# Per-node work of an aggregation layer moved into its edge sweep, 512 nodes at a time, and the comparison's ramp moved from PSUM to SBUF

## The chip, the cores and the metric

The kernel runs on one core of one Trainium2 chip. The metric is device time in microseconds for one execution; the median of three runs is 9715.68 us (9711.59 to 9721.79).

## What is computed

A graph network with 12,500 nodes (`N`) of 64 features and 212,500 edges sorted by destination. First come three convolution layers, each a sum over the incoming edges, with a residual and a layer norm behind them. Then come two aggregation layers (the part that the change touches), and a second residual and norm. An aggregation layer is, cut to what matters:

```python
m = concat([x[dst], x[src], e]) @ Wp.T + bp               # one message per edge
ssum, cnt = segment_sum(m, dst), segment_sum(ones, dst)
mean, mean_sq = ssum / max(cnt, 1), segment_sum(m * m, dst) / max(cnt, 1)
std = sqrt(max(mean_sq - mean * mean, 0) + 1e-5)
agg = concat([mean, segment_min(m, dst), segment_max(m, dst), std, ssum])
out = concat([x, agg, agg * amp, agg * att]) @ Wo.T + bo  # amp, att: from the degree
out = batch_norm_over_nodes(out @ Wl.T + bl); x = relu(out)
```

## The kernel before, in words

`prepare` (L212) makes tables and folds the weights: `WeightSteps` (L124) multiplies the blocks of `Wo` by `Wl` on TensorE (L175) and copies them to `w.post` (L199). `load_shared` (L2140) brings the tables and weights back to SBUF after the convolutions. Each aggregation layer is then three stages behind each other, with a barrier between them: `pna_pass`, `pna_nodes`, `batch_norm`.

**`pna_pass` (L1575), the sweep over the edges.** 208 groups of 1024 edges, four groups to a turn (`SLOTS` is 4, `TURNS` is 52). The part of a message that depends only on the destination node is not in the sweep; it is added per node later. For group g:

- GpSimd issues eight indirect DMAs (L1663), each of which fetches 128 rows of `q_rows` by indices that stand in SBUF (`idx`), into slot g mod 4 of `data`. Before a group it waits for its indices (`s_idx`) and for the slot to be read (`s_t`). The indices of a slot are written by ScalarE (L1750) behind the split of the group that used the slot last. So GpSimd may run up to four groups ahead of the group that VectorE reads.
- TensorE multiplies the edge features (L1675, `p_feat`). VectorE adds data and `p_feat` (L1778, `make_t`). ScalarE makes the negated and the squared copy (L1746, L1747). TensorE turns the features to rows (L1730, `p_turn`).
- VectorE runs a scan with resets over the turned messages (L1811), which gives running maxima; TensorE turns them back (L1683), and ScalarE copies them (L1755).
- VectorE builds the one-hot matrices `hot` for the next group (L542, `build_hot`): it compares a ramp 0 to 127, broadcast 16 times, with 16 places per partition, each broadcast 128 times. 2048 results per partition. The ramp is `chip.p_ramp`, in PSUM; the places (`chip.ends`) are float32 in SBUF.
- TensorE sums with the one-hots (L1689 for sums, L1694 for maxima) into `part`, and VectorE adds `part` to the window of the node accumulator (L1783, `finish`). `acc2` is [128, 2, 12800] in SBUF: sums and sums of squares in one plane, maxima of the negated and the plain message in the other.

The order on each engine is that of `body` for the four groups of a turn: on VectorE `make_t`, `build_hot`, scan, `finish`; on TensorE `front`, `turn_back`, sums, turn, maxima. SyncE loads `feat` and `reset` for two groups at once. The two inputs of each of VectorE's four operations are these: data in SBUF and `p_feat` in PSUM (L1778); `p_ramp` in PSUM and places in SBUF (L542); `reset` in SBUF and `p_turn` in PSUM (L1811); `acc` in SBUF and `part` in PSUM (L1783).

**`pna_nodes` (L1828), the per-node work.** 25 chunks of 512 nodes, run as a software pipeline with two buffers: `moments` (L1972), the square (L1937), `variance` (L1976, L1979), the root (L1947), `x` turned (L1898, L1932), the node's own message part (L1905, L1926), its products with count and has-edge flag on GpSimd (L1959, L1960), the additions of `stats` (L1984 to L1988), six products with the folded weights (L1915), and `scale` (L1996 to L2004), which writes the result into `acc2`. Six small DMAs per chunk bring `x` and the degree rows.

**`batch_norm` (L2013)** takes mean and variance over all nodes and writes the rows of the next layer.

In a convolution pass (`conv_pass`, L631) there is a comparison of the same form as `build_hot`, at L1134, beside indirect DMAs of GpSimd at L828:

```python
return v.tensor_tensor(hot[:, n % 2], chip.ramp16[:, :].unsqueeze(1).broadcast_to([P, GC, P]),
                       places.unsqueeze(2).broadcast_to([P, GC, P]), ALU.is_equal)
```

There the ramp (float16) and the places (int16) both stand in SBUF. L1284 and L1290 are small operations of the same passes with both inputs in SBUF.

Of the kernel before, what the change touches and what calls it, by code (L numbers as in the profile page):

```python
# [16 lines left out]
I32 = mybir.dt.int32  # L17
# [8 lines left out]
P = 128  # L26
# [81 lines left out]
class PnaWeights:  # L108


    def __init__(self, sb):
        self.edge = sb("w_edge_feat", [G * FE, G, D])
        self.node = sb("w_node", [D + 1, 2 * D])
        self.source = sb("w_source", [D, D])


        self.post = sb("w_post", [P, 3, 3 * D])
        self.post_bias = sb("w_post_bias", [D, 1])
        self.gamma = sb("w_gamma", [D, 1])
        self.beta = sb("w_beta", [D, 1])  # L120
        self.tiles = (self.edge, self.node, self.source, self.post, self.post_bias, self.gamma, self.beta)


class WeightSteps:  # L124
# [3 lines left out]
    def __init__(self, sb, sem, shared, w, layer, weights):  # L128
# [26 lines left out]
        self.loads += [(wo[:, to:18:6, :], theirs[:, of:16:5, :]) for to, of in enumerate((1, 3, 2, 4, 5))]  # L155
# [9 lines left out]
    def tensor(self, pe, ident):  # L165
# [16 lines left out]
    def scalar(self, nc, act, own):  # L182
# [10 lines left out]
        for n, (k, m, rows) in enumerate(self.parts):  # L193
# [4 lines left out]
            else:  # L198
                nc.scalar.copy(to(slice(0, rows)), self.folded(n, slice(0, rows)))  # L199
        for j in range(G):  # L200
            nc.scalar.activation(w.edge[:, j, :], p_e[:, 0:D], ACT.Identity, scale=own[:, j:j + 1])
# [10 lines left out]
def prepare(chip, x_pad, src_cols, dst_pad, dst_cols, heads, col_ends, col_heads, firsts, slot_heads, flags, parts,  # L212
# [11 lines left out]
    with ExitStack() as ctx:  # L224
# [8 lines left out]
        pna_ends = sb("pna_ends", [P, NG + 1, 2 * G])  # L233
# [63 lines left out]
        def _(sp):  # L297
# [26 lines left out]
            count = 32  # L324
# [30 lines left out]
        def _(v):  # L355
# [132 lines left out]

            v.memset(wf[:, 0, 0:1], 1.0)
# [88 lines left out]
def finished_quads(chip, eng, k, body, ready=None):  # L578

    bound = lambda at: eng.value_load(chip.quads[0:1, bass.ds(at, 1)], min_val=0, max_val=QUADS)  # L580
# [994 lines left out]
def pna_pass(chip, w, q_rows, src_cols, ea_blocks, flags):  # L1575
# [8 lines left out]
    with ExitStack() as ctx:  # L1584
# [15 lines left out]
        chip.p_ramp = ps("p_ramp", [P, P])  # L1600
# [14 lines left out]
        s_ramp = sem("s_ramp")  # L1615
# [4 lines left out]
        s_added_x = sem("s_added_x")  # L1620
        block = ctx.enter_context(nc.Block())
        last_k = NG // SLOTS - 1

# [9 lines left out]
        def _(sp):  # L1633
# [14 lines left out]

            for two in range(SLOTS // 2):
# [19 lines left out]
        def _(pe):  # L1669
# [65 lines left out]

            pe.wait_ge(s_ready, 1)
            front(0, 0)
            turns(pe, body)
            sum_stage(NG, SLOTS - 1)

        @block.scalar
        def _(act):
# [14 lines left out]
            def body(k, r, has_next):  # L1757
                i = k * SLOTS + r
                copy_back(i)
                if has_next:  # L1760
                    split(i + 1, (r + 1) % SLOTS)
                    indices(i + SLOTS + 1, (r + 1) % SLOTS)

            for r in range(SLOTS):
                indices(r, r)
            nc.scalar.copy(chip.p_ramp[:, :], chip.ramp[:, :]).then_inc(s_ramp, 1)
            split(0, 0)
            indices(SLOTS, 0)
            turns(act, body)
            copy_back(NG)  # L1770

        @block.vector
        def _(v):
# [29 lines left out]
            def body(k, r, has_next):  # L1803
# [9 lines left out]
                finish(i, (r + 1) % 2)  # L1813

            for n, (s, count) in enumerate(((s_t, SLOTS), (s_bcopy, 1), (s_added_x, 1))):
# [7 lines left out]
            v.wait_ge(s_ramp, 1)  # L1823
            turns(v, body)
            finish(NG, 1)


def pna_nodes(chip, w, x_rows, rows):  # L1828

    nc = chip.nc
    acc = chip.acc2
    low, high = slice(0, D), slice(D, P)
    cnt_row, rden_row, has_row, att_row, amp_row = (rows[n] for n in range(5))
    with ExitStack() as ctx:
        sb, ps, sem = chip.scope(ctx)
        xin = sb("xin", [P, 2, B, D])  # L1840
        xt = sb("xt", [D + 1, 2, CH])
        cnt = sb("cnt", [D, 2, CH])
        rden = sb("rden", [P, 2, CH])
        has = sb("has", [P, 2, CH])
        scales = sb("scales", [P, 2, CH])
        pn = sb("pn", [P, 2, CH])
        mom = sb("mom", [P, 2, CH])
        var = sb("var", [P, 2, CH])
        stat_a = sb("stat_a", [P, 2, CH])
        stat_b = sb("stat_b", [P, 2, CH])  # L1850
        stat_c = sb("stat_c", [P, 2, CH])
        z = sb("z", [D, 2, CH])
        z_sum = sb("z_sum", [D, CH])
        eps = sb("eps", [P, 1])
        p_x = ps("p_x", [D, 2, CH])
        p_p = ps("p_p", [P, 2, CH])
        p_wide = ps("p_wide", [P, 2, CH])
        p_att = ps("p_att", [D, 2, CH])
        s_x = [sem(f"s_x{i}") for i in (0, 1)]
        s_rden = [sem(f"s_rden{i}") for i in (0, 1)]  # L1860
        s_deg = [sem(f"s_deg{i}") for i in (0, 1)]
        s_sc = [sem(f"s_sc{i}") for i in (0, 1)]
        names = "turn xt p pn mom sq dv var sd xc hasp cp stats post zz zsum y eps".split()
        s = {name: sem("s_" + name) for name in names}
        block = ctx.enter_context(nc.Block())

        @block.sync
        def _(sp):
            def load(c, i, n):
                reused(sp, s["turn"], c)  # L1870
                gate(sp)
                sp.dma_start(xin[:, i], rows_of(x_rows, c)).then_inc(s_x[i], 16)
                reused(sp, s["mom"], c)
                gate(sp)
                sp.dma_start(rden[:, i, :], spread(rden_row, c, P)).then_inc(s_rden[i], 16)

            def load_degrees(c, i, n):
                reused(sp, s["stats"], c)
                gate(sp)
                sp.dma_start(cnt[:, i, :], spread(cnt_row, c, D)).then_inc(s_deg[i], 16)  # L1880
                sp.dma_start(has[:, i, :], spread(has_row, c, P)).then_inc(s_deg[i], 16)

            def load_scales(c, i, n):
                reused(sp, s["zz"], c)
                gate(sp)
                sp.dma_start(scales[low, i, :], spread(att_row, c, D)).then_inc(s_sc[i], 16)
                sp.dma_start(scales[high, i, :], spread(amp_row, c, D)).then_inc(s_sc[i], 16)

            pipeline(sp, (0, load), (1, load_degrees), (3, load_scales))

        @block.tensor
        def _(pe):
            def turn(c, i, n):
                pe.wait_ge(s_x[i], n * 16 + 16)
                reused(pe, s["xt"], c)
                gate(pe)
                for b in range(B):
                    t = pe.transpose(p_x[:, i, b * P:(b + 1) * P], xin[:, i, b, :], chip.ident[:, :])  # L1898
                t.then_inc(s["turn"], 1)

            def node_part(c, i, n):
                pe.wait_ge(s["xt"], c + 1)
                reused(pe, s["pn"], c)
                gate(pe)
                pe.matmul(p_p[:, i, :], w.node[:, :], xt[:, i, :], start=True, stop=True).then_inc(s["p"], 1)  # L1905

            def post(c, i, n):
                pe.wait_ge(s["stats"], c + 1)
                pe.wait_ge(s["sd"], c + 1)
                pe.wait_ge(s["xc"], c + 1)  # L1910
                reused(pe, s["y"], c)
                gate(pe)
                for p_out, cols in ((p_wide, slice(0, P)), (p_att, slice(P, P + D))):
                    for m, stat in enumerate((stat_a, stat_b, stat_c)):
                        t = pe.matmul(p_out[:, i, :], w.post[:, m, cols], stat[:, i, :],  # L1915
                                      start=(m == 0), stop=(m == 2))
                t.then_inc(s["post"], 1)

            pipeline(pe, (2, node_part), (1, turn), (4, post))

        @block.scalar
        def _(act):
            def node_part(c, i, n):
                act.wait_ge(s["p"], c + 1)
                reused(act, s["stats"], c)
                nc.scalar.copy(pn[:, i, :], p_p[:, i, :]).then_inc(s["pn"], 1)  # L1926

            def features(c, i, n):
                act.wait_ge(s["turn"], c + 1)
                reused(act, s["xc"], c)  # L1930
                reused(act, s["p"], c)
                nc.scalar.copy(xt[0:D, i, :], p_x[:, i, :]).then_inc(s["xt"], 1)  # L1932

            def squares(c, i, n):
                act.wait_ge(s["mom"], c + 1)
                reused(act, s["sd"], c)
                nc.scalar.activation(var[high, i, :], mom[low, i, :], ACT.Square).then_inc(s["sq"], 1)  # L1937

            def copy_x(c, i, n):
                act.wait_ge(s["xt"], c + 1)  # L1940
                reused(act, s["post"], c)
                nc.scalar.copy(stat_c[high, i, :], xt[0:D, i, :]).then_inc(s["xc"], 1)

            def deviation(c, i, n):
# [345 lines left out]
```

## Time and profile before

| | us |
|---|---|
| median of three runs | 9715.68 |
| the profiled execution's own time | 9711.7 |
| its span, first to last instruction | 9709.8 |
| TensorE busy | 7346.2 (76%) |
| GpSimd busy | 5935.5 (61%) |
| VectorE busy | 4577.2 (47%) |
| ScalarE busy | 2446.2 (25%) |
| mean granted TensorE clock, share of full | 0.863 |

The profile is one execution recorded by the hardware. An engine's busy time leaves out waits and the issuing of instructions, so GpSimd's 61% does not hold the time between one indirect DMA and the next. The convolutions fill the span up to about 4700 us, and the two aggregation layers run from 4844.7 to 9616.3 us with the batch norms between and behind them.

### The profile page before, as it was taken

What the parts mean: (1) busy time and instruction counts of PE and PEld (TensorE: products, weight loads), DVE (VectorE), ACT (ScalarE), POOL (GpSimd) and SP (SyncE); (2) the same over time, 40 slices, a digit from 0 to 9 for tenths busy, and PEclk for the clock granted to TensorE, in tenths of its full rate; (3) what the DMA queues carried; (4) which work ended last, traced back from release to release, by engine and by line L of the source; (5) the groups of instructions that cost most, each with busy time, mean ns of one, the idle gap of its engine ahead of it and who ended that gap; (6) DMA issues with size and microseconds to landing.
All of it is one profiled execution on the core that took longest, in us unless ns stands there. A gap on an engine that the chain in (4) does not pass through costs nothing. (4 is left out here: it accounts for less than half of the span.)

```text
span 9709.8 us, 173890 instructions
## 1 busy us (share of the span) xinstructions
PE 7346.2 (76%) x56184; PEld 6195.3 (64%) x56185; DVE 4577.2 (47%) x5872; ACT 2446.2 (25%) x3986; POOL 5935.5 (61%) x6001
## 2 busy tenths in 40 slices
PE   3787777777888868888677777777777777777775
PEld 2565656556777768888566666666546666666652
DVE  5555555552211121111265555555666555555567
ACT  2454554540000000000122222222232222222223
POOL 2444444436777757777277777777527777777752
PEclk9888988888888889899688888888878888888887
DMA  4444444446666666666522222222232222222223
GB/s 127 149 149 148 161 145 153 148 144 214 243 237 238 229 213 243 249 251 250 135 56 59 60 60 59 59 59 59 78 94 56 61 59 59 59 59 59 59 78 86
DMA packets 565784, 1238.68 MB, mean 128 GB/s; under 512 B 311858, under 2 KB 391833, under 8 KB 536267
## 3 DMA queue, kind: packets, MB, share of 16 engines
q1 hardware_dynamic: 365316, 756.64, 22.5%
q0 software_dynamic: 187232, 233.06, 11.0%
q10 hardware_dynamic: 13160, 248.05, 6.4%
q8 instruction: 36, 0.59, 0.0%
q14 instruction: 40, 0.33, 0.0%
HBM read 955.22 MB, written 282.08 MB: 127 GB/s over the span
## 5 line engine op out<-in xcount | busy, mean ns | idle before, releaser
L828 POOL DMA_INDIRECT data<-h_parts,idx x2508 | 2595.3, 1035 | 2046.6 <-issue 1024.5
L1663 POOL DMA_INDIRECT data<-q_rows,idx x3328 | 3142.6, 944 | 1121.7 <-issue 1012.7
L949 PE MATMUL p_z<-hs,adj 128*128 128x192 bf16 x22638 | 2272.0, 261 | 285.9 <-DMA adj<-counted 153.1
L949 PEld LDWEIGHTS p_z<-hs,adj 128*128 128x128 bf16 x22638 | 2075.6, 105 | 590.8 <-issue 398.5
L1683 PE MATMUL p_back<-ident,run 128*128 128x128 f32 x3344 | 585.5, 333 | 1043.3 <-DVE run L1811 1043.2
L1683 PEld LDWEIGHTS p_back<-ident,run 128*128 128x128 f32 x3344 | 468.2, 171 | 1374.5 <-issue 1374.5
L1778 DVE TENSOR_TENSOR t<-data,p_feat 128x512 f32<-128x512 f32 x416 | 285.5, 687 | 1845.4 <-DMA data<-q_rows,idx 1843.9
L1689 PE MATMUL part<-hot,t 128*128 128x128 f32 x6688 | 1103.6, 335 | 44.5 <-issue 44.5
L1689 PEld LDWEIGHTS part<-hot,t 128*128 128x128 f32 x6688 | 1077.2, 252 | 45.3 <-issue 45.3
L1044 ACT CAST adj<-p_count 128x1012 bf16<-128x1012 f32 x836 | 911.4, 1100 | 605.6 <-PE p_count L938 597.8
L1811 DVE TENSOR_TENSOR_SCAN run<-reset,run,p_turn 128x1024 f32<-128x1024 bf16 x416 | 971.8, 2336 | 12.9 <-PE p_turn L1730 12.4
L542 DVE TENSOR_TENSOR hot<-p_ramp,ends 128x2048 f32<-128x2048 f32 x416 | 949.5, 2282 | 0.0
L1755 ACT COPY back<-p_back 128x1024 f32<-128x1024 f32 x418 | 423.1, 1012 | 1987.1 <-PE p_back L1683 1987.1
L1694 PE MATMUL part<-hot,back 128*128 128x128 f32 x6688 | 815.1, 275 | 0.0
L1694 PEld LDWEIGHTS part<-hot,back 128*128 128x128 f32 x6688 | 779.8, 192 | 0.0
L1230 DVE TENSOR_TENSOR acc<-acc,p_node 64x128 f32 x231 | 64.0, 277 | 1305.0 <-PE p_node L963 1305.0
L1746 ACT ACTIVATE t<-t 128x512 f32<-128x512 f32 x416 | 262.2, 630 | 1270.2 <-DVE t L1778 1270.2
L1208 DVE TENSOR_SCALAR high_hot<-iota,code 128x1078 f16<-128x1078 f16 x838 | 427.9, 522 | 277.5 <-PE p_count L938 274.0
L938 PE MATMUL p_count<-high_hot,low_hot 128*128 128x506 f16 x1672 | 554.4, 417 | 0.0
L1067 ACT COPY zs<-p_z 128x192 f32<-128x192 f32 x231 | 74.0, 320 | 1902.8 <-PE p_z L949 1878.3
L1134 DVE TENSOR_TENSOR hot<-ramp,place 128x1408 bf16<-128x1408 f16 x310 | 502.4, 1621 | 8.3 <-issue 8.1
L1730 PE MATMUL p_turn<-ident,t 128*128 128x128 f32 x3328 | 456.2, 282 | 0.0
(298 smaller groups left out, 7028.5 us busy)
## 6 DMA issues: line engine op xcount, KB each, us to landing
adj<-counted SPq DMA_DIRECT2D x152, 3136.0 KB
counted<-adj ACTq DMA_DIRECT2D x76, 3136.0 KB
reset<-flags SPq DMA_DIRECT2D x208, 512.0 KB
data<-q_rows,idx POOLq DMA_INDIRECT x3328, 2.4
data<-h_parts,idx POOLq DMA_INDIRECT x2508
feat<-in_ea_blocks SPq DMA_DIRECT2D x208, 128.0 KB
ea<-in_ea_cols SPq DMA_DIRECT2D x154, 88.0 KB
rden<-node_rows SPq DMA_DIRECT2D x50, 256.0 KB
```

Source lines behind the costliest of these rows:

```text
L542: return v.tensor_tensor(hot.rearrange("p t j n -> p (t j) n"), chip.p_ramp[:, :].unsqueeze(1).broadcast_to([P, 2 * G, P]), places.unsquee ...
L828: pool.indirect_dma_start(out=data[:, p, j, 0:PARTS], out_offset=None, in_=table[:, :], in_offset=bass.IndirectOffsetOnAxis(ap=idx[:, p, j ...
L938: mm = pe.matmul(p_count[:, m % 2, a, 0:BANK], low_hot[:, q % 2, i, :], high_hot[:, m % 2, a * BANK:(a + 1) * BANK], start=True, stop=True)
L949: mm = pe.matmul(p_z[:, 0:PARTS], adj[:, (q + 1) % 2, hi, :], hs[:, hi, :], start=(hi == 0), stop=(hi == BLOCKS - 1))
L1044: nc.scalar.copy(to, p_count[:, m % 2, :, 0:BANK].rearrange("p a (h w) -> p a h w", w=WIN))\
L1134: return v.tensor_tensor(hot[:, n % 2], chip.ramp16[:, :].unsqueeze(1).broadcast_to([P, GC, P]), places.unsqueeze(2).broadcast_to([P, GC, ...
L1663: pool.indirect_dma_start(out=data[:, r, j, :], out_offset=None, in_=q_rows[:, :], in_offset=bass.IndirectOffsetOnAxis(ap=idx[:, r, j:j + ...
L1683: b = pe.transpose(p_back[:, j * P:(j + 1) * P], run[:, par, j * P:(j + 1) * P], chip.ident[:, :])
L1689: pe.matmul(part[:, x, 0, :], t3[:, slot, j, 1:3, :].rearrange("p b f -> p (b f)"), hot[:, par, 0, j, :], start=(j == 0), stop=(j == G - 1))
L1694: m = pe.matmul(part[:, x, 1, :], back[:, j, :], hot[:, par, 1, j, :], start=(j == 0), stop=(j == G - 1))
L1730: m = pe.transpose(p_turn[:, j * P:(j + 1) * P], t3[:, r, j, 0:2, :].rearrange("p b f -> p (b f)"), chip.ident[:, :])
L1811: v.tensor_tensor_scan(run[:, r % 2, :], reset[:, r, :], p_turn[:, :], run[:, (r + 1) % 2, GE - 1:GE], ALU.add, ALU.max).then_inc(s_run, 1)
```

## The change

The function `pna_nodes` is gone, and its work for 512 nodes ("a quad" of 128-node blocks) is done inside `pna_pass`, once the sweep has passed those nodes. A table `chip.nodes`, made in `prepare` from the first destination node of each turn, says which quads are finished; SyncE, TensorE, ScalarE and VectorE look into it once a turn (after group 0 of the turn, SyncE after its loads) and once after the sweep. GpSimd has no part in it. The work uses the sweep's PSUM tiles (`p_turn`, `p_feat`, `p_back`) with one set of buffers, so it is a serial chain over the engines and TensorE and VectorE don't go on with the sweep until it is through. The additions of `stats` are gone: TensorE adds the node's own part by a fourth folded weight block (`w.post[:, 3]`). `p_ramp` is gone: `build_hot` reads the ramp from SBUF, and the places are int16 in SBUF.

```diff
-        self.post = sb("w_post", [P, 3, 3 * D])
+        self.post = sb("w_post", [P, 4, 3 * D])
...
+        for k in range(3):
+            n = len(self.parts) + k
+            for i, of in enumerate((0, 2, 3)):
+                pe.matmul(self.folded(n, slice(0, D)), self.wo[:, 6 * k + of, :], wl_t[:, :], start=(i == 0), stop=(i == 2))
+            pe.matmul(self.folded(n, slice(D, P)), self.wo[:, 6 * k + 4, :], wl_t[:, :], start=True, stop=True)
...
+            v.memset(pna_quads[:, 0:2], 0)
+            v.tensor_scalar(pna_quads[:, 2:TURNS + 1], rows[:, 0, SLOTS::SLOTS], 9, None, ALU.arith_shift_right)
+            v.memset(pna_quads[:, TURNS + 1:], QUADS)
...
-    return v.tensor_tensor(hot.rearrange("p t j n -> p (t j) n"), chip.p_ramp[:, :].unsqueeze(1).broadcast_to([P, 2 * G, P]),
+    return v.tensor_tensor(hot.rearrange("p t j n -> p (t j) n"), chip.ramp[:, :].unsqueeze(1).broadcast_to([P, 2 * G, P]),
...
-        chip.p_ramp = ps("p_ramp", [P, P])
...
+        p_x, p_own, p_wide, p_att = p_turn[low, 0:CH], p_turn[:, CH:], p_feat[:, 0, :], p_back[low, 0:CH]
...
+        def nodes(eng, k, body, ready=None):
+
+            finished_quads(chip, eng, k - 1, body, ready, chip.nodes)
...
+            def load_nodes(n):
+                sp.wait_ge(s_nodes, n + 1)
...
+                sp.wait_ge(s_loads, n * LOADS + 16)
...
+                sp.dma_start(x_in[:, :, :], rows_of(x_rows, n)).then_inc(s_loads, 16)
+                sp.dma_start(rden[:, :], spread(rden_row, n, P)).then_inc(s_loads, 16)
...
             with sp.Fori(1, TURNS) as k:
                 for two in range(SLOTS // 2):
                     load(k, two, False)
+                nodes(sp, k, load_nodes)
+            nodes(sp, TURNS, load_nodes)
...
+            def of_nodes(n):
+                pe.wait_ge(s_loads, n * LOADS + (LOADS + 16))
+                gate(pe)
+                for b in range(B):
+                    t = pe.transpose(p_x[:, b * P:(b + 1) * P], x_in[:, b, :], chip.ident[:, :])
+                t.then_inc(s_x_turned, 1)
+
+                def post(m, of, start=False, stop=False):
+                    pe.matmul(p_wide, w.post[:, m, 0:P], of, start=start, stop=stop)
+                    return pe.matmul(p_att, w.post[:, m, P:], of, start=start, stop=stop)
+
+                pe.wait_ge(s_moments, n + 1)
...
+                post(1, acc[:, 1, at_nodes(n)], start=True)
+                pe.wait_ge(s_x_t, n + 1)
...
+                pe.matmul(p_own, w.node[:, :], x_t[:, :], start=True, stop=True).then_inc(s_own, 1)
+                pe.wait_ge(s_x_beside, n + 1)
...
+                post(2, acc[:, 0, at_nodes(n)])
+                pe.wait_ge(s_sd, n + 1)
...
+                post(0, moments[:, :])
+                pe.wait_ge(s_own_scaled, n + 1)
...
+                post(3, own[:, :], stop=True).then_inc(s_post, 1)
+                pe.wait_ge(s_nodes, n + 2)
...
+            def turn_of_four(k, r, has_next):
+                body(k, r, has_next)
+                if r == 0:
+                    nodes(pe, k, of_nodes, lambda: scanned(k))
...
+                nc.scalar.copy(x_t[low, :], p_x).then_inc(s_x_t, 1)
...
+                nc.scalar.activation(rden[high, :], moments[low, :], ACT.Square).then_inc(s_squares, 1)
+                nc.scalar.copy(acc[high, 0, at_nodes(n)], p_x).then_inc(s_x_beside, 1)
...
+                nc.scalar.activation(moments[high, :], moments[high, :], ACT.Sqrt, bias=eps[high, 0:1]).then_inc(s_sd, 1)
...
+                v.tensor_tensor(moments[:, :], acc[:, 0, at_nodes(n)], rden[:, :], ALU.mult).then_inc(s_moments, 1)
...
+                v.scalar_tensor_tensor(out=moments[high, :], in0=rden[high, :], scalar=-1.0, in1=moments[high, :],
+                                       op0=ALU.mult, op1=ALU.add).then_inc(s_var, 1)
...
+                v.tensor_scalar(moments[high, :], moments[high, :], 0.0, None, ALU.max).then_inc(s_var, 1)
...
+                v.tensor_tensor(own[:, :], own[:, :], p_own, ALU.mult).then_inc(s_own_scaled, 1)
...
+                v.tensor_tensor(moments[low, :], scales[high, :], p_wide[high, :], ALU.mult)
+                v.tensor_tensor(own[low, :], scales[low, :], p_att, ALU.mult).then_inc(s_z, 1)
...
+                v.tensor_tensor(moments[low, :], moments[low, :], own[low, :], ALU.add).then_inc(s_z, 1)
...
+                v.scalar_tensor_tensor(out=acc[low, 0, at_nodes(n)], in0=p_wide[low, :], scalar=w.post_bias[:, 0:1],
+                                       in1=moments[low, :], op0=ALU.add, op1=ALU.add).then_inc(s_nodes, 1)
...
-def pna_nodes(chip, w, x_rows, rows):
...
-        chip.ends = sb("ends", [P, NG + 1, 2 * G])
+        chip.ends = sb("ends", [P, NG + 1, 2 * G], I16)
...
-            pna_pass(chip, ws[0], q_rows, src_cols, ea_blocks, flags)
-            pna_nodes(chip, ws[0], x1, rows)
+            pna_pass(chip, ws[0], q_rows, src_cols, ea_blocks, flags, x1, rows)
```

## Rows read from the trace of the kernel before

**Rows 1.** Windows: sweep 1, nodes 1, sweep 2, nodes 2; busy us (count) per engine.

```profile
core 0: us, PE busy (x) PEld busy (x) DVE busy (x) ACT busy (x) POOL busy (x), PEclk, DMA share, GB/s
4844.70:6944.60 2099.90, 1549.83 (x10440) 1382.68 (x10440) 1159.97 (x838) 468.29 (x833) 1571.33 (x1664) 0.87 0.24 59
6944.60:7189.90 245.30, 200.36 (x450) 71.80 (x450) 219.23 (x277) 74.56 (x125) 74.43 (x50) 0.87 0.37 107
7267.80:9367.20 2099.40, 1554.40 (x10440) 1387.25 (x10440) 1160.05 (x838) 468.33 (x833) 1571.22 (x1664) 0.87 0.24 59
9367.20:9616.30 249.10, 202.04 (x450) 72.70 (x450) 220.77 (x277) 74.66 (x126) 74.32 (x50) 0.85 0.36 106
```

**Rows 2.** Source line L1663: the sweep's indirect DMAs, their durations, and what ended idle time.

```profile
L1663 POOL DMA_INDIRECT data<-q_rows,idx x3328: 940/945/997, 4844.7 to 9344.7; - x196
...
  issue: 1012.7, 3324
...
DMA to landing us min/median/max: 2.3/2.4/3.3
```

**Rows 3.** Timeline of sweep 1: start us, us, engine, line, operation, tiles.

```profile
4936.62 2.28 DVE L542 TENSOR_TENSOR hot<-p_ramp,ends 128x2048 f32<-128x2048 f32 x1
4937.17 0.95 POOL L1663 DMA_INDIRECT data<-q_rows,idx  x1 [0.31 <-issue]
...
4946.51 2.28 DVE L542 TENSOR_TENSOR hot<-p_ramp,ends 128x2048 f32<-128x2048 f32 x1
4947.16 0.94 POOL L1663 DMA_INDIRECT data<-q_rows,idx  x1 [0.30 <-issue]
...
5506.30 2.28 DVE L542 TENSOR_TENSOR hot<-p_ramp,ends 128x2048 f32<-128x2048 f32 x1
...
5506.64 0.94 POOL L1663 DMA_INDIRECT data<-q_rows,idx  x1 [0.30 <-issue]
```

**Rows 4.** Timeline of sweep 2.

```profile
8308.88 2.28 DVE L542 TENSOR_TENSOR hot<-p_ramp,ends 128x2048 f32<-128x2048 f32 x1
...
8309.38 0.94 POOL L1663 DMA_INDIRECT data<-q_rows,idx  x1 [0.30 <-issue]
```

**Rows 5.** Timeline of a convolution pass, GpSimd and VectorE beside each other.

```profile
3008.52 1.62 DVE L1134 TENSOR_TENSOR hot<-ramp,place 128x1408 bf16<-128x1408 f16 x1 [0.15 <-issue]
3008.76 2.20 POOL L828 DMA_INDIRECT data<-h_parts,idx  x1 [0.30 <-issue]
...
3011.26 0.94 POOL L828 DMA_INDIRECT data<-h_parts,idx  x1 [0.30 <-issue]
```

**Rows 6.** The same pass, a smaller operation with both inputs in SBUF.

```profile
3038.71 0.42 DVE L1290 SCALAR_TENSOR_TENSOR conv<-conv,out 128x256 f32<-128x256 f32 x1
3038.79 1.16 POOL L828 DMA_INDIRECT data<-h_parts,idx  x1 [0.30 <-issue]
```

**Rows 7.** Groups of the page (count, busy us, mean ns) for the convolutions.

```profile
L828 POOL DMA_INDIRECT data<-h_parts,idx x2508 | 2595.3, 1035 | 2046.6 <-issue 1024.5
...
L1134 DVE TENSOR_TENSOR hot<-ramp,place 128x1408 bf16<-128x1408 f16 x310 | 502.4, 1621 | 8.3 <-issue 8.1
```

**Rows 8.** Timeline of both node stages: two matmul instructions at either clock, and VectorE.

```profile
7181.36 0.68 DVE L1997 TENSOR_TENSOR z<-scales,p_att 64x512 f32<-64x512 f32 x1
7181.52 1.02 PE L1915 MATMUL p_wide<-stat_b,w_post 128*128 128x512 f32 x2
...
9562.17 2.04 PE L1915 MATMUL p_wide<-stat_a,w_post 128*128 128x512 f32 x2 [3.52 <-DVE stat_c L1988]
```

**Rows 9.** Timeline: the last scans of sweep 1 and its last addition.

```profile
6917.01 2.33 DVE L1811 TENSOR_TENSOR_SCAN run<-reset,run,p_turn 128x1024 f32<-128x1024 bf16 x1
...
6929.01 2.34 DVE L1811 TENSOR_TENSOR_SCAN run<-reset,run,p_turn 128x1024 f32<-128x1024 bf16 x1
...
6936.90 2.35 DVE L1811 TENSOR_TENSOR_SCAN run<-reset,run,p_turn 128x1024 f32<-128x1024 bf16 x1 [3.04 <-PE p_turn L1730]
...
6944.17 0.42 DVE L1783 TENSOR_TENSOR acc<-acc,part 128x256 f32 x1 [4.61 <-PE part L1694]
```

**Rows 10.** Timeline of the weight folding in prepare, one layer.

```profile
83.79 4.23 PE L175 MATMUL p_fold<-wl_t,wo 64*128 64x64 f32 x18 [0.46 <-ACT embed L187]
```

More of the change, by code:

```diff
@@ L154, in __init__ @@
                       (wo[:, 5, :], theirs[:, 0, :])]
-        self.loads += [(wo[:, to:18:6, :], theirs[:, of:16:5, :]) for to, of in enumerate((1, 3, 2, 4, 5))]
+        self.loads += [(wo[:, to:18:6, :], theirs[:, of:16:5, :]) for to, of in enumerate((1, 4, 2, 3, 5))]
         self.parts = [(k, m, P if m < 2 or k == 0 else D) for k in range(3) for m in range(3)]
@@ L199, in scalar @@
                 nc.scalar.copy(to(slice(0, rows)), self.folded(n, slice(0, rows)))
+        for k in range(3):
+            nc.scalar.copy(w.post[:, 3, k * D:(k + 1) * D], self.folded(len(self.parts) + k, slice(0, P)))
         for j in range(G):
@@ L323, in _ @@
                 sp.dma_start(rows_of_it, tile[:, :, :]).then_inc(s_kept, 16)
-            count = 32
+            sp.dma_start(kept.quads, pna_quads[:, :]).then_inc(s_kept, 16)
+            count = 48
             for layer, w in enumerate(ws):
@@ L575, in repeats, with finished_quads @@
             body(n, eng.snap((before + n).with_bounds(min_val=1, max_val=NGC * most)))
-def finished_quads(chip, eng, k, body, ready=None):
-    bound = lambda at: eng.value_load(chip.quads[0:1, bass.ds(at, 1)], min_val=0, max_val=QUADS)
+def finished_quads(chip, eng, k, body, ready=None, table=None):
+    table = chip.quads if table is None else table
+    bound = lambda at: eng.value_load(table[0:1, bass.ds(at, 1)], min_val=0, max_val=QUADS)
     low, high = bound(k + 1), bound(k + 2)
@@ L1620, in pna_pass @@
         s_added_x = sem("s_added_x")
+        cnt_row, rden_row, has_row, att_row, amp_row = (node_rows[n] for n in range(5))
+        low, high = slice(0, D), slice(D, P)
+        x_in = sb("x_in", [P, B, D])
+        x_t = sb("x_t", [D + 1, CH])
+        rden = sb("rden", [P, CH])
+        own = sb("own", [P, CH])
+        scales = sb("scales", [P, CH])
+        moments = sb("moments", [P, CH])
+        eps = sb("eps", [P, 1])
+        p_x, p_own, p_wide, p_att = p_turn[low, 0:CH], p_turn[:, CH:], p_feat[:, 0, :], p_back[low, 0:CH]
+        s_ones = sem("s_ones")
+        s_loads = sem("s_loads")
+        s_x_turned = sem("s_x_turned")
+        s_x_t = sem("s_x_t")
+        s_x_beside = sem("s_x_beside")
+        s_moments = sem("s_moments")
+        s_squares = sem("s_squares")
+        s_var = sem("s_var")
+        s_sd = sem("s_sd")
+        s_own = sem("s_own")
+        s_own_scaled = sem("s_own_scaled")
+        s_post = sem("s_post")
+        s_z = sem("s_z")
+        s_nodes = sem("s_nodes")
         block = ctx.enter_context(nc.Block())
         last_k = NG // SLOTS - 1
+        LOADS = 6 * 16
+        def nodes(eng, k, body, ready=None):
+            finished_quads(chip, eng, k - 1, body, ready, chip.nodes)
+        at_nodes = lambda n: bass.ds(n * CH, CH)
         def turns(eng, body):
@@ L1822, in _ @@
             make_t(0, 0)
-            v.wait_ge(s_ramp, 1)
             turns(v, body)
             finish(NG, 1)
-def pna_nodes(chip, w, x_rows, rows):
[L1834 to L1944, printed above, removed]
-                act.wait_ge(s["var"], c + 1)
-                reused(act, s["post"], c)
-                nc.scalar.activation(stat_b[high, i, :], var[high, i, :], ACT.Sqrt,
-                                     bias=eps[high, 0:1]).then_inc(s["sd"], 1)
-            act.wait_ge(s["eps"], 1)
-            pipeline(act, (3, copy_x), (2, node_part), (1, features), (3, deviation), (2, squares))
-        @block.gpsimd
-        def _(pool):
-            def scale_node_part(c, i, n):
-                pool.wait_ge(s["pn"], c + 1)
-                pool.wait_ge(s_deg[i], n * 32 + 32)
-                reused(pool, s["post"], c)
-                pool.tensor_tensor(has[:, i, :], has[:, i, :], pn[:, i, :], ALU.mult).then_inc(s["hasp"], 1)
-                pool.tensor_tensor(stat_c[low, i, :], cnt[:, i, :], pn[low, i, :], ALU.mult).then_inc(s["cp"], 1)
-            pipeline(pool, (3, scale_node_part))
-        @block.vector
-        def _(v):
-            span = lambda c: bass.ds(c * CH, CH)
-            def moments(c, i, n):
-                v.wait_ge(s_rden[i], n * 16 + 16)
-                reused(v, s["stats"], c)
-                reused(v, s["sq"], c)
-                v.tensor_tensor(mom[:, i, :], acc[:, 0, span(c)], rden[:, i, :], ALU.mult).then_inc(s["mom"], 1)
-            def variance(c, i, n):
-                v.wait_ge(s["sq"], c + 1)
-                v.scalar_tensor_tensor(out=var[high, i, :], in0=var[high, i, :], scalar=-1.0,
-                                       in1=mom[high, i, :], op0=ALU.mult, op1=ALU.add).then_inc(s["dv"], 1)
-                v.wait_ge(s["dv"], c + 1)
-                v.tensor_scalar(var[high, i, :], var[high, i, :], 0.0, None, ALU.max).then_inc(s["var"], 1)
-            def stats(c, i, n):
-                v.wait_ge(s["hasp"], c + 1)
-                reused(v, s["post"], c)
-                v.tensor_tensor(stat_a[low, i, :], has[low, i, :], mom[low, i, :], ALU.add)
-                v.tensor_tensor(stat_a[high, i, :], has[high, i, :], acc[high, 1, span(c)], ALU.add)
-                v.tensor_tensor(stat_b[low, i, :], acc[low, 1, span(c)], has[low, i, :], ALU.subtract)
-                v.wait_ge(s["cp"], c + 1)
-                v.tensor_tensor(stat_c[low, i, :], stat_c[low, i, :], acc[low, 0, span(c)], ALU.add)\
-                 .then_inc(s["stats"], 1)
-            def scale(c, i, n):
-                v.wait_ge(s["post"], c + 1)
-                v.wait_ge(s_sc[i], n * 32 + 32)
-                if not isinstance(c, int) or c >= 1:
-                    v.wait_ge(s["zsum"], c)
-                v.tensor_tensor(z[:, 0, :], scales[high, i, :], p_wide[high, i, :], ALU.mult)
-                v.tensor_tensor(z[:, 1, :], scales[low, i, :], p_att[:, i, :], ALU.mult).then_inc(s["zz"], 1)
-                v.wait_ge(s["zz"], c + 1)
-                if not isinstance(c, int) or c >= 1:
-                    v.wait_ge(s["y"], c)
-                v.tensor_tensor(z_sum[:, :], z[:, 0, :], z[:, 1, :], ALU.add).then_inc(s["zsum"], 1)
-                v.wait_ge(s["zsum"], c + 1)
-                v.wait_ge(s["stats"], c + 1)
-                v.scalar_tensor_tensor(out=acc[low, 0, span(c)], in0=p_wide[low, i, :],
-                                       scalar=w.post_bias[:, 0:1], in1=z_sum[:, :],
-                                       op0=ALU.add, op1=ALU.add).then_inc(s["y"], 1)
-            v.memset(xt[D:, :, :], 1.0)
-            v.memset(eps[:, :], EPS_STD).then_inc(s["eps"], 1)
-            pipeline(v, (5, scale), (3, variance), (3, stats), (1, moments))
@@ L2013, in batch_norm @@
+            nodes(v, TURNS, of_nodes, lambda: added(TURNS))
 def batch_norm(chip, w, out_rows=None, out_chip=None, next_w=None, q_rows=None):
@@ L2157, in _ @@
                 count += 16
+            sp.dma_start(chip.nodes[:, :], kept.quads).then_inc(s_kept, 16)
+            count += 16
             sp.wait_ge(s_kept, count)
@@ L2165, in __init__ @@
         held = lambda name, shape, dt=F32: nc.dram_tensor(name, shape, dt, kind="Internal").ap()
-        self.ends = held("kept_ends", [P, NG + 1, 2 * G])
+        self.ends = held("kept_ends", [P, NG + 1, 2 * G], I16)
+        self.quads = held("kept_quads", [1, TURNS + 2], I32)
         self.regs = held("kept_regs", [1, 3, NG + 1], I32)
```

60 lines of the change are left out of this document (51 added, 9 removed).

## The prediction

> **What bounds the kernel now.** I cut the span into stages with the view of windows, since the change touches only the aggregation layers. Each layer has a sweep of 2099.9 or 2099.4 us and a node stage of 245.3 or 249.1 us behind it [rows 1]. The reader should see that the node stage is a stage of its own in which TensorE and VectorE do the work and GpSimd hardly any, while in the sweep no engine looks full: TensorE 74%, VectorE 55%, GpSimd 75% busy.
>
> The view by source line says who bounds the sweep. The 3328 indirect DMAs take 945 ns each, never over 997 ns, and 3324 of them follow the one before by nothing but issue, 1012.7 us in all, so 0.30 us each [rows 2]. GpSimd is back to back at 0.945 + 0.305 = 1.25 us, and eight to a group make 10.0 us; 208 groups make 2080 us of the 2100. Whatever holds up GpSimd in the sweep is paid in full. Whatever delays the other engines is free up to a point: GpSimd may be four groups ahead. A group's rows land 2.4 us after its last issue [rows 2], which is 11.15 us after its first, and the slot and its indices are wanted again at 40 us. With the addition and ScalarE's split in between that leaves some 26 us.
>
> **The change part by part.**
>
> *The node stages as stages.* They go: 245.3 + 249.1 = 494.4 us less.
>
> *The quad inside the sweep.* TensorE's chain is the longest: after `moments` four `post` steps of four matmul instructions each and one product of two, eighteen. Two of the wide kind take 1.02 us at the full clock and 2.04 us at half [rows 8], so nine pairs make 9.2 or 18.4 us. VectorE's `moments` ahead and four operations behind, at 0.68 to 0.74 us, add 3.6 us. ScalarE's square and root and VectorE's variance lie beside the second and third step. A quad is so 13 to 22 us, and I take 17, since the node stages ran at a granted clock of 0.87 and 0.85 [rows 1], between the levels of 1.2 and 2.4 GHz, and a serial chain leaves gaps. In a turn VectorE then reaches its next `make_t` about 5.5 + 17 − 11.5 = 11 us late, under the 26 us. What is queued behind it: the next scans, and with them TensorE's turns. TensorE needs 1549.8 / 208 = 7.5 us a group [rows 1], so a lateness of 11 us is worked off in four or five groups, and quads come every 8.5 groups (512 nodes with 17 edges). The table, worked out from the destinations, gives one quad in every second turn, one in turn 51, and one after the sweep. The 23 others per layer cost nothing; GpSimd's queue covers them, and were that cover gone each would cost up to 17 us, 780 in all. Of SyncE's six loads per quad, each waits only for a quad that was done a turn earlier, and the next `feat` and `reset` behind them are wanted a turn later: nothing.
>
> *The last two quads.* The one of turn 51 comes when only three groups and the last stage are left. Two scans that stood 10.0 and 12.0 us apart can close up to the 7.9 us of the last ones [rows 9], so 6 of its 17 us are absorbed and 11 stay. The quad after the sweep stands bare: 17. Its checks and the block's end: 1. Per layer 29, both 58 (with 13 or 22 for a quad: 42 to 78).
>
> *The ramp in SBUF.* `hot` now has both inputs in SBUF. No operation of today's sweep has, and there no indirect DMA was ever longer than 997 ns [rows 2] though `hot` lay beside two at a time. A convolution pass has one of this form, L1134, also ramp against int16 places: it runs from 3008.52 to 3010.14, and the indirect DMA that began at 3008.76 took 2.20 us instead of 0.945, ending at 3010.96, 0.82 us after it; the next began after the usual 0.30 [rows 5]. An undisturbed one would end 0.82 us after a point 0.13 us behind its start. So: at 0.13 us GpSimd reads its indices, and it is held until VectorE's operation ends. L1290, 0.42 us and float32, does the same: it ends at 3039.13, the DMA at 3039.95, again 0.82 later [rows 6]. Over the whole program L828 averages 1035 ns [rows 7], 225 us above 2508 × 0.945, for 310 of L1134 and few others: 0.7 us for each operation of 1.62, with GpSimd running only part of the time.
>
> For `hot` I lay this law over today's phases. The DMA that begins next after `hot` reads at its start + 0.13, and `hot` ends 2.28 after its own start: 4938.90 − 4937.30 = 1.60, 4948.79 − 4947.29 = 1.50, 5508.58 − 5506.77 = 1.81 [rows 3], 8311.16 − 8309.51 = 1.65 [rows 4]; mean 1.64. The phase is no accident, because `hot` follows the landing of a DMA of the same row of starts. Two groups at each sweep's end have no DMA beside them, so 412 × 1.64 = 676 us more. Bounds: reads come every 1.25 us, so an operation of 2.28 covers at least one and holds it for 1.03 to 2.28 us: 424 to 939 us. None of it hides, since GpSimd is the bound.
>
> The Trainium skill, page SBUF — State Buffer, section Who interferes with whom, says that a VectorE instruction with two SBUF inputs contends with a GpSimd instruction that reads SBUF. By that rule, too, this part of the change costs, and the convolution's rows agree (2.20 us for 0.945).
>
> *VectorE's own operations in a quad.* Three have both inputs in SBUF (0.68 us), and the maximum of 0.42 us may count too. One of length L that falls anywhere holds GpSimd for L²/2.5 on average: 3 × 0.19 + 0.07 = 0.64 us, for 48 quads 31 us (0 to 60).
>
> *The rest.* Twelve more matmuls per layer in the weight folding at 4.23 / 18 = 0.24 us are 6 us at most [rows 10], six copies lie beside others, and the table of places is half as large to store and load. Between −3 and +6; I take 0.
>
> **Sum**, against the profiled execution's 9711.7 us (span 9709.8; it lies 4 us under the median of 9715.7): 9711.7 − 494.4 + 58 + 676 + 31 = 9982.3. On the median's footing 9985 us, 2.8% slower. The change takes half a millisecond off and pays it back through GpSimd.
>
> **Rivals.**
>
> *The ramp does not hold GpSimd* (ends on the other side). If a broadcast input from SBUF is read once, or if the wait of L828 came from something else in the convolutions, the sweep stays at 2100 us: 9711.7 − 494.4 + 58 = 9275, between 9250 and 9310. For it: no row shows float32 with a 16-fold broadcast. Against: L1134 has the same broadcasts, and rows 5 and 6 fit one law to 0.01 us. It decides from the point where a hold is under 0.98 us per group: 494.4 − 58 − 31 = 405 us for 412 groups. In the same section the Trainium skill says that an earlier probe did not see `tensor_tensor` stall DMAs, inferring that descriptor generation needs the write interface. That reading would give this rival's time; the 2.20 us speak against it. Chance 0.07.
>
> *The cover runs out.* A sweep at half clock all through needs 7.5 × 0.87 / 0.5 = 13 us a group on TensorE. If a quad is 22 us and TensorE stays slow behind it, lateness passes 26 us, by some 7 us for each of 46 quads: 320 more, about 10300. Against: the product at half clock stands behind 3.52 us of idling [rows 8], and a TensorE that is late doesn't idle. Chance 0.03.
>
> *The table doesn't work as said* and all 25 quads run after the sweep: 24 × 21 us per layer more, about 10990. The destinations speak against it. Chance 0.01.
>
> **How the numbers follow.** My forecast has a chance of 0.87; its own 80% is 9860 to 10090, from a hold of 1.35 to 1.9 us per group and the ends of the quads' terms. The range needs no other case: 9850 to 10100. No change that this measurement can tell is within 0.2%, 19 us. At the lowest bound of the hold (424 us) and of the last quads (42) the sum would be 9714, so a small part lies there: faster 0.08, same 0.02, slower 0.90.
>
> **What would show it.** In the changed profile: L1663 at a mean of about 0.945 + 1.64/8 = 1.15 us, with one of eight at 2.2 to 3.0 us, each ending 0.82 us after `hot`; each sweep about 2480 us from first DMA to the norm; GpSimd still ended by issue alone; TensorE's share of the sweep lower per group; one quad per two turns of 13 to 22 us. I am wrong if L1663 keeps its maximum under 1.0 us, if `hot` is the one that gets longer, or if GpSimd shows waits for `s_t` or the indices.

## The result, and the profile after

The changed kernel takes 9904.3 us (median of 8 runs, 9896.7 to 9910.8), against 9710.2 us for the kernel before (8 runs): a ratio of 1.0198, with a 95% interval from 1.0187 to 1.0209. It is slower by 2.0%; 9985 had been forecast, with a range of 9850 to 10100.

The first view to read is again the windows by stage: both sweeps, from the first indirect DMA to the last addition, and what follows each up to the batch norm. Columns are as in [rows 1].

```profile
core 0: us, PE busy (x) PEld busy (x) DVE busy (x) ACT busy (x) POOL busy (x), PEclk, DMA share, GB/s
4851.00:7269.70 2418.70, 1841.27 (x10968) 1459.27 (x10969) 1296.47 (x1030) 518.90 (x929) 1881.62 (x1664) 0.85 0.24 60
7269.70:7290.90 21.20, 14.23 (x22) 3.57 (x22) 5.29 (x9) 2.44 (x5) 0.00 (x0) 0.71 0.00 0
7369.30:9797.10 2427.80, 1819.79 (x10968) 1437.09 (x10968) 1296.23 (x1030) 519.34 (x929) 1890.42 (x1664) 0.85 0.24 60
9797.10:9815.60 18.50, 11.36 (x22) 3.00 (x22) 5.29 (x8) 2.43 (x5) 0.00 (x0) 0.89 0.00 0
```

The node stages of 245.3 and 249.1 us have become 21.2 and 18.5 us, one quad each. The sweeps have grown by 319 and 328 us. GpSimd issues the same 1664 indirect DMAs in each, but is busy for 1882 and 1890 us where it had been for 1571 [rows 1]. The view by source line shows how (to be held against [rows 2]):

```profile
L1724 POOL DMA_INDIRECT data<-q_rows,idx x3328: 939/945/3059, 4851.0 to 9765.5; - x196
its engine sat idle before it (us, times) until:
  issue: 1006.4, 3303
  DVE scratch L1959: 143.8, 2
  ACT idx L1851: 7.0, 23
```

The median is still 945 ns, but the longest is 3059, and nothing new makes GpSimd wait between two of them: the 23 waits put down to indices are 7.0 us in all, 0.3 us each, which is the usual step from one DMA to the next [rows 2]. The time is inside the instructions. The page has the mean, and the comparison that the experiments show to be the cause:

```profile
L1724 POOL DMA_INDIRECT data<-q_rows,idx x3328 | 3772.0, 1133 | 1157.2 <-issue 1006.4
...
L555 DVE TENSOR_TENSOR hot<-ramp,ends 128x2048 f32<-128x2048 f32 x416 | 950.7, 2285 | 0.5 <-issue 0.4
```

1133 ns where the page of before had 944 (3142.6 us busy for the same 3328): 3772.0 − 3142.6 = 629.4 us more over both layers. The comparison itself is as long as before, 2285 ns. One place of the timeline shows the law:

```profile
6002.24 2.28 DVE L555 TENSOR_TENSOR hot<-ramp,ends 128x2048 f32<-128x2048 f32 x1
6002.41 2.93 POOL L1724 DMA_INDIRECT data<-q_rows,idx  x1 [0.30 <-issue]
6005.64 0.94 POOL L1724 DMA_INDIRECT data<-q_rows,idx  x1 [0.30 <-issue]
...
6010.75 2.28 DVE L555 TENSOR_TENSOR hot<-ramp,ends 128x2048 f32<-128x2048 f32 x1
6011.89 1.96 POOL L1724 DMA_INDIRECT data<-q_rows,idx  x1 [0.30 <-issue]
```

The comparison ends at 6004.52 and the DMA at 6005.34, which is 0.82 later; the second pair ends at 6013.03 and 6013.85, again 0.82. It is the law read from [rows 5, 6] in the convolutions. Counted over the trace, 410 of 416 comparisons hold one DMA each, by 622.0 us in all, 1.52 us each; the other six, three at each sweep's end, have no indirect DMA beside them.

### The profile page after: what moved, and what is told of

It reads as the page before. It is cut to its first block and busy times, and to the rows that moved or that the text cites. A ratio compares the mean times of both kernels' runs of the same rounds, so it can differ in the third digit from the quotient of the medians.

```text
span 9909.3 us, 178265 instructions
## 1 busy us (share of the span) xinstructions
PE 7528.5 (76%) x56432; PEld 6185.1 (62%) x56433; DVE 4423.8 (45%) x5729; ACT 2404.2 (24%) x3940; POOL 6415.7 (65%) x5901
## 3 DMA queue, kind: packets, MB, share of 16 engines
q1 hardware_dynamic: 362120, 748.77, 21.9%
## 5 line engine op out<-in xcount | busy, mean ns | idle before, releaser
L1724 POOL DMA_INDIRECT data<-q_rows,idx x3328 | 3772.0, 1133 | 1157.2 <-issue 1006.4
L1750 PE MATMUL part<-hot,t 128*128 128x128 f32 x6688 | 1043.4, 323 | 45.0 <-issue 45.0
L1744 PEld LDWEIGHTS p_back<-ident,run 128*128 128x128 f32 x3344 | 491.1, 175 | 924.7 <-issue 924.7
L1750 PEld LDWEIGHTS part<-hot,t 128*128 128x128 f32 x6688 | 1020.9, 241 | 45.5 <-issue 45.5
L555 DVE TENSOR_TENSOR hot<-ramp,ends 128x2048 f32<-128x2048 f32 x416 | 950.7, 2285 | 0.5 <-issue 0.4
L1736 PE MATMUL p_feat<-w_edge_feat,feat 128*128 128x512 f32 x832 | 482.4, 665 | 237.0 <-DVE acc L1953 171.2
```

The costliest lines, as they stand in the source:

```text
L1724: pool.indirect_dma_start(out=data[:, r, j, :], out_offset=None, in_=q_rows[:, :], in_offset=bass.IndirectOffsetOnAxis(ap=idx[:, r, j:j + ...
L1736: pe.matmul(p_feat[:, r % 2, :], feat[:, r, :], w.edge[:, :, :].rearrange("p j f -> p (j f)"), start=True, stop=True).then_inc(s_feat, 1)
L1744: b = pe.transpose(p_back[:, j * P:(j + 1) * P], run[:, par, j * P:(j + 1) * P], chip.ident[:, :])
L1750: pe.matmul(part[:, x, 0, :], t3[:, slot, j, 1:3, :].rearrange("p b f -> p (b f)"), hot[:, par, 0, j, :], start=(j == 0), stop=(j == G - 1))
```

## The experiments

No kernel leaves work out: each moves it, splits it or adds to it. The kernel before was run again beside them: at 9709.7 us beside experiments 1, 2, 5 and the comparison in two, at 9714.4 us beside the comparison in four and experiments 4 and 6.

**1. The ramp back in PSUM, the quads kept.**

```diff
-    return v.tensor_tensor(hot.rearrange("p t j n -> p (t j) n"), chip.ramp[:, :].unsqueeze(1).broadcast_to([P, 2 * G, P]),
+    return v.tensor_tensor(hot.rearrange("p t j n -> p (t j) n"), chip.p_ramp[:, :].unsqueeze(1).broadcast_to([P, 2 * G, P]),
...
+        chip.p_ramp = ps("p_ramp", [P, P])
...
+            nc.scalar.copy(chip.p_ramp[:, :], chip.ramp[:, :]).then_inc(s_ramp, 1)
```

> The changed kernel with the ramp back in PSUM, all else kept (the places stay int16). Theory (the change is two effects that add: the quads save, the ramp in SBUF holds GpSimd): the sweep's indirect DMAs go back from a mean of 1133 ns to about 947 (a few holds by the small all-SBUF operations of the quads stay), 3328 x 0.186 = 619 us less than 9904, so about 9285, 425 us under the kernel before, within 15. Rival (the quads also lengthen the sweep, by lateness that reaches GpSimd once its period is 10.0 and not 11.5 us): 9330 to 9600, and GpSimd shows idle time before L1724 that is ended by VectorE or ScalarE.

Measured: 9286.2 us, ratio 0.9569 (0.9556 to 0.9583). The page's group, and the sweeps' windows:

```profile
L1726 POOL DMA_INDIRECT data<-q_rows,idx x3328 | 3156.8, 949 | 1157.6 <-issue 1003.3
```

```profile
4841.10:6955.70 2114.60, 1722.12 (x10969) 1339.43 (x10970) 1296.96 (x1030) 515.50 (x929) 1577.05 (x1664) 0.90 0.26 69
6955.70:6976.70 21.00, 14.09 (x22) 3.56 (x22) 5.29 (x8) 2.39 (x4) 0.00 (x0) 0.71 0.00 0
```

The mean is 949 ns, and the sweep holds 24 quads of TensorE and VectorE work in 2114.6 us, against 2099.9 without them [rows 1]. The theory holds, the rival falls. This version beats both kernels, by 4.3% and 6.2%.

**2. Only the ramp in SBUF, in the kernel before.**

```diff
-    return v.tensor_tensor(hot.rearrange("p t j n -> p (t j) n"), chip.p_ramp[:, :].unsqueeze(1).broadcast_to([P, 2 * G, P]),
+    return v.tensor_tensor(hot.rearrange("p t j n -> p (t j) n"), chip.ramp[:, :].unsqueeze(1).broadcast_to([P, 2 * G, P]),
```

> The kernel before with one edit, the ramp read from SBUF (places float32, node stage as it was). Theory: 412 comparisons hold GpSimd for 1.5 to 1.65 us each, 620 to 680 us more than 9710, so 10330 to 10390; the indirect DMAs are at a mean of 1.13 to 1.15 us. Rival (the hold comes from the int16 places, or from the quads' operations beside the sweep): 9710, and no indirect DMA over 1.0 us.

Measured: 10333.5 us, ratio 1.0641 (1.0625 to 1.0657), 624 us more.

```profile
L1663 POOL DMA_INDIRECT data<-q_rows,idx x3328 | 3767.3, 1132 | 1121.9 <-issue 1012.9
L542 DVE TENSOR_TENSOR hot<-ramp,ends 128x2048 f32<-128x2048 f32 x416 | 950.2, 2284 | 0.0
```

The hold is there with float32 places and without quads, 412 of 412 times and 1.52 us each. The two parts add: −424 for the quads alone and +624 for the ramp alone make +200, and together they measured +194.

**3. The comparison in two and in four operations,** ramp in SBUF.

```diff
+    for n in range(PARTS_OF_HOT):
+        at = slice(n * 2 * G // PARTS_OF_HOT, (n + 1) * 2 * G // PARTS_OF_HOT)
+        size = 2 * G // PARTS_OF_HOT
+        ins = v.tensor_tensor(wide[:, at, :], chip.ramp[:, :].unsqueeze(1).broadcast_to([P, size, P]),
+                              places[:, at].unsqueeze(2).broadcast_to([P, size, P]), ALU.is_equal)
```

> The changed kernel with the comparison as two operations of 1024 results each (about 1.22 us), both inputs in SBUF. Theory A (the hold is for one instruction, and a waiting GpSimd is let in between two): a read that falls into the first half waits for its end, about 0.6 us on average, and after it the next read is 1.25 us off, so it can fall into the second half's rest only for a moment: 0.5 to 0.9 us per group in place of 1.52, 9905 - 250 to 9905 - 420 plus some 0.06 us each for the added instruction: 9490 to 9680. Theory B (the second operation takes the port before GpSimd can): the hold is as before or longer, 9900 to 9960, and a held DMA ends 0.82 us after the second operation.

> The changed kernel with the comparison as four operations of 512 results (about 0.6 us apart). In two halves the hold was for one instruction at a time (188.9 us in all). Theory: a read that falls into one of four waits for that one's end, 0.3 us on average and no more than 0.6 us, so some 0.3 x 412 = 125 us of hold, and 9395 to 9440 in all, slightly under the two halves' 9471. Rival (four operations in a row are taken as one, or catch two reads): 9470 or more.

Measured: 9471.5 us in two (ratio 0.9756, 0.9741 to 0.9770), 9374.4 us in four (0.9646, 0.9631 to 0.9661). Both are under the range that was expected for them, so theory A has the right sign but a hold that was sized too large: counted over the traces it is 188.9 us in two and 91.4 us in four pieces, which is 0.46 and 0.22 us a group for 1.52 in one piece. The timeline of the kernel with two shows one DMA let in between the halves (the two are one row, 2.35 us long):

```profile
6003.28 2.35 DVE L560 TENSOR_TENSOR hot<-ramp,ends 128x1024 f32<-128x1024 f32 x2
6004.00 1.31 POOL L1730 DMA_INDIRECT data<-q_rows,idx  x1 [0.31 <-issue]
```

It ends at 6005.31; less 0.82 that is 6004.49. The first half ended at 6004.50, while the second ran to 6005.63. So the hold lasts for one instruction and no longer, even when the next stands ready.

**4. The places in PSUM, the ramp in SBUF.** ScalarE copies the 16 places of the next group into a PSUM tile.

```diff
+            def places(entry):
+                nc.scalar.copy(p_places[:, :], chip.ends[:, bass.ds(entry, 1), :].rearrange("p a j -> p (a j)")).then_inc(s_places, 1)
...
-                build_hot(chip, v, hot[:, r % 2], i + 1).then_inc(s_hot, 1)
+                v.wait_ge(s_places, i + 1)
+                build_hot(chip, v, hot[:, r % 2], p_places[:, :]).then_inc(s_hot, 1)
```

> The changed kernel with the ramp left in SBUF, and the 16 places of each group copied by ScalarE into PSUM ahead of the comparison. Theory (what holds GpSimd is that both inputs stand in SBUF, whichever of them): the holds by the comparison are gone as with the ramp in PSUM, 9286, and no more than 20 us on top for ScalarE's added copy. Rival (the ramp with its 16-fold broadcast is what holds the port): still about 9900.

Measured: 9284.9 us, ratio 0.9557 (0.9544 to 0.9570), the same as experiment 1.

```profile
L1725 POOL DMA_INDIRECT data<-q_rows,idx x3328 | 3150.0, 947 | 1158.1 <-issue 1000.5
...
L554 DVE TENSOR_TENSOR hot<-ramp,p_places 128x2048 f32<-128x2048 f32 x416 | 948.7, 2281 | 0.5 <-issue 0.4
```

So it is not the ramp from SBUF with its broadcast that holds GpSimd, but the comparison with both inputs in SBUF, and either one in PSUM is enough to end it.

**5. All quads behind the sweep,** from experiment 1.

```diff
-            v.tensor_scalar(pna_quads[:, 2:TURNS + 1], rows[:, 0, SLOTS::SLOTS], 9, None, ALU.arith_shift_right)
+            v.memset(pna_quads[:, 2:TURNS + 1], 0)
```

> The kernel with the ramp in PSUM, but the table says that no quad is finished in the sweep, so that all 25 of a layer run behind it, one after another (same result). Theory (23 or 24 quads per layer cost nothing in the sweep and their full 15 us plus some 4 us of waiting for loads behind it): 48 quads x 19 = 910 us more than with the ramp in PSUM, less about 12 us per layer that the quad of turn 51 costs there: about 10170 (10050 to 10250). Rival (a quad costs in the sweep what it costs behind it, since TensorE is the true bound): within 100 us of the kernel with the ramp in PSUM.

Measured: 10350.1 us, ratio 1.0663 (1.0647 to 1.0679), 1064 us above experiment 1 where 880 had been expected, and above the expected range. The theory's sign holds, its price was too low: in the trace the 25 quads of layer 1 take 22.1 us each (6956.2 to 7509.6), a chain of 15.6 and some 6.5 in which nothing but SyncE's six loads run:

```profile
7101.30 0.74 DVE L1956 SCALAR_TENSOR_TENSOR acc<-p_feat,w_post_bias,moments 64x512 f32 x1
7102.54 0.38 SPq L1703 DMA_DIRECT2D x_in<-x_rows  x1
...
7108.88 0.69 DVE L1941 TENSOR_TENSOR moments<-acc,rden 128x512 f32<-128x512 f32 x1 [6.84 <-DMA scales<-node_rows]
```

Those waits don't exist in the sweep, where the loads come a turn ahead. The two-buffered node stage of before did a chunk in 245.3 / 25 = 9.8 us [rows 1]; the quads win only because the sweep covers them.

**6. How much the sweep covers.** Useless work of VectorE at the head of each quad, in the kernel of experiment 1 (80 or 200 in the place of n).

```diff
+                v.tensor_reduce(idle[:, 0:n], chip.ramp[:, :].unsqueeze(1).broadcast_to([P, n, P]), AX_X, ALU.add)
                 v.tensor_tensor(moments[:, :], acc[:, 0, at_nodes(n)], rden[:, :], ALU.mult).then_inc(s_moments, 1)
```

> The kernel with the ramp in PSUM, with 10.8 us of useless work of VectorE (a sum over 80 x 128 elements with one input in SBUF) at the head of each quad. Theory (GpSimd's lead of four groups covers a quad; the trace of the kernel with the ramp in PSUM shows some 10 us of it left after each quad): the 46 quads inside cost 0 to 2 us each, the two at each sweep's end 10.8 each: 9286 + 43 + 0 to 90 = 9330 to 9420. Rival (each quad's length is on the path): 50 x 10.8 = 540 more, 9830.

> The same with 26.7 us of useless work. Theory: this is more than the lead that is left (10 us), and 8.5 groups at 6.3 us each plus a quad of 42 us are 95 us where GpSimd needs 85, so each of 46 quads costs 10 to 17 us and the two last ones 26.7: 9286 + 107 + 460 to 780 = 9850 to 10170, with idle time of GpSimd that is ended by VectorE or ScalarE. Rival (each quad's length is on the path): 50 x 26.7 = 1335 more, 10620.

Measured: 9531.0 us with 10.8 us more per quad (ratio 0.9811, 0.9796 to 0.9826), and 10368.3 us with 26.7 more (1.0677, 1.0656 to 1.0699). Both lie above the theory's range and under the rival's 9830 and 10620, so the cover is real but thinner than was thought. With the two last quads of each sweep taken off (43 and 107 us), 46 quads cost 202 and 975 us, which is 4.4 of 10.8 and 21 of 26.7 us each: some 6 us of what is added stay covered. What GpSimd waits for, and where, in the kernel with 26.7:

```profile
POOL data L1727 <- ACT idx L1854: 1000.9, 134, 23.4
```

```profile
6089.04 0.69 DVE L1896 TENSOR_TENSOR t<-data,p_feat 128x512 f32<-128x512 f32 x1 [2.65 <-PE p_feat L1739]
6092.84 0.18 ACT L1854 CAST idx<-src_near 128x8 int32 x1
6093.87 0.94 POOL L1727 DMA_INDIRECT data<-q_rows,idx  x1 [22.81 <-ACT idx L1854]
```

Two things had been missed. Behind a quad ScalarE writes the indices 3.8 us after `make_t` begins and not 1.8 as in the sweep of before, because it copies the turned maxima back first; GpSimd starts 0.85 us after they are written. And the lead of four groups must be won back before the next quad. With 10.8 us added, quads that are two turns apart start 85.0 us after one another on average; less the 10.8, a quad and the catch-up of its eight groups take about 74 us, an estimate, where GpSimd takes 80 for eight groups. The spare is some 6 us a quad, not 26.

## Why the prediction was right

**The bound and the sign.** GpSimd's back-to-back DMAs bounded the sweep, whatever held them was paid in full, and the hold outweighed the node stages. Experiments 1, 2 and 4 show each of these apart. The rival in which the ramp does not hold GpSimd would have been at 9275; that is where experiment 1 lies (9286.2) once the ramp is back in PSUM.

**The sum, term by term,** in the profiled executions (9711.7 before, 9911.2 after, +199.5 where +270.6 was forecast):

| term | forecast | measured | from |
|---|---|---|---|
| node stages gone | −494.4 | −494.4 | rows 1 |
| hold by the comparison | +676 | +622.0 | 410 of 1.52 us, forecast 412 of 1.64 |
| holds by a quad's own operations | +31 | +7.0 | counted over the trace |
| last two quads of each sweep | +58 | +57.4 | last DMA to batch norm 51.6 and 49.2 us, before 21.9 and 21.5 |
| the rest | 0 | +7.5 | 6.3 of it ahead of sweep 1 |

The 6.3 us ahead of sweep 1 are not shown to come from the change: in the kernels of the experiments that have the quads, sweep 1 began anywhere from 4834.8 to 4854.3 us. From the first DMA to the norm the sweeps took 2440 and 2446 us where about 2480 had been forecast, since the hold was smaller.

The first mis-sized term is the hold. The prediction laid it over the phases of the kernel before, and counted 412 comparisons with a DMA beside them where there were 410. But a held DMA ends 0.82 us after the comparison, and so sets the phase of all that follow; the phase after the change is another one than that of before. Experiment 2 has no quads and the same 1.52 us, so the quads are not what moved it. Why it settles at 1.52 rather than at another value was not followed up.

The second is the holds by the quad's own operations, 7.0 for 31. All 7.0 come from the sum L1950. `moments` has two inputs in SBUF too, but in all 48 quads of the sweep a DMA began 0.585 to 0.607 us after it, and with the read 0.13 us later the 0.69 us of the operation were just over. The prediction's step "one of length L that falls anywhere" failed there: after a comparison that held GpSimd, nothing falls anywhere. With the ramp in PSUM (experiment 1) the phases are looser, and three of the operations hold DMAs, 46 of them for 13.4 us in all. The fourth that the prediction named, the maximum of 0.42 us, held none there or in the changed kernel, but that was the phase and not the operation, as the rule below shows.

**The last two quads** came out nearly to the microsecond by luck, through two errors that met. A quad took 15.1 us on average (14.1 to 17.6) and not 17; the last two of a sweep took 32.3 and 29.9 us together where 34 had been forecast. But less of it was absorbed: 2.6 and 2.2 us per sweep, with the checks taken off, where the forecast had 5. Behind a quad the chain over the engines has to start anew: scans stand at 7223.46 and, behind the quad, at 7249.47, and only then every 6.26 us.

```profile
7223.46 2.34 DVE L1925 TENSOR_TENSOR_SCAN run<-reset,run,p_turn 128x1024 f32<-128x1024 bf16 x1
...
7249.47 2.35 DVE L1925 TENSOR_TENSOR_SCAN run<-reset,run,p_turn 128x1024 f32<-128x1024 bf16 x1 [2.63 <-PE p_turn L1791]
...
7255.73 2.35 DVE L1925 TENSOR_TENSOR_SCAN run<-reset,run,p_turn 128x1024 f32<-128x1024 bf16 x1 [0.54 <-PE p_turn L1791]
```

**"The 23 others per layer cost nothing"** held: GpSimd never waited longer for indices than its usual 0.3 us. But the reason given was too generous. It put 26 us of cover against 11 us of lateness; experiment 6 shows that, in the kernel with the ramp in PSUM, more than about 6 us more per quad begins to cost. In the changed kernel the hold itself widened the cover, since a group took GpSimd 11.5 us and not 10.0.

**The rule on two SBUF inputs.** VectorE's comparison held an indirect DMA 412 times of 412 in experiment 2. The Trainium skill, page SBUF — State Buffer, section Who interferes with whom, says that an instruction of VectorE with two SBUF inputs contends with a GpSimd instruction that reads SBUF; the trace agrees, 2.93 us for 0.945. The other remark of that section, that `tensor_tensor` was not seen to stall DMAs, does not carry over to an indirect DMA whose indices stand in SBUF: the same 2.93 us decide against it. That a DMA is held at the reading of its indices is inferred from the point 0.13 us behind its start; no run moved the indices.

**Two inputs are not the only case.** The maximum of a quad is a `tensor_scalar` with one input, `moments`, read from SBUF and written back there. In the kernel with 10.8 us added:

```profile
5627.79 0.42 DVE L1948 TENSOR_SCALAR moments<-moments 64x512 f32<-64x512 f32 x1
5627.86 1.17 POOL L1727 DMA_INDIRECT data<-q_rows,idx  x1 [0.30 <-issue]
```

The DMA ends at 5629.03, 0.82 us after the maximum. In the comparison in four and in both kernels of experiment 6, 13 DMAs began 74 to 262 ns after a maximum did, and all 13 ended 0.81 to 0.83 us after it. Another operation with one SBUF input, the added sum of experiment 6 (`tensor_reduce`), held none of some 1400 DMAs beside it. What tells the two apart was not tested.

## What to carry to other kernels

When GpSimd issues indirect DMAs back to back and is the bound, look at every VectorE operation beside it for the place of both inputs: for a two-input operation one input in PSUM, even a copied constant, keeps GpSimd free. Don't take an operation with one input for harmless either; look in the trace at how long the DMAs beside it take. If no PSUM is left, several short operations cost much less than a long one. Moving a stage under another engine's lead is worth its whole length as long as the engines that do it catch up before the next piece; compare the period of the catch-up with the bound's, not only the lateness with the lead. Judge two edits that land together one by one: here −424 and +624 us hid in +194.

## What the runs showed of the hardware that was not expected

A comparison of 2.28 us in one piece held GpSimd for 1.52 us, in two of 1.22 for 0.46 and in four for 0.22, with 416 groups in each. The other way round there is hardly a cost: in 18 cases of the changed kernel's trace a DMA began within 0.04 us of the comparison's start and was not held, and the comparison took 2.30 to 2.36 us instead of 2.28. So a DMA that comes first delays VectorE by no more than 0.08 us, and not for its own 0.94 us.
